# Splitting eight further blocks of the first sweep into rounded and residual parts

## The diff under test

Eight blocks of the first sweep that serve only the first product are split as well ("solo"): s = 6 and 7 in rows 2, 3 and 4, and s = 7 in rows 5 and 6. They are counted among the row's shared blocks, so ScalarE rounds them and VectorE forms their residuals, in the order of the shared ones. The features a of chunks 6 and 7 are rounded in row 1, into the still unused places of features b of these chunks, with their residual beside them; features b of a chunk is written there only after the chunk's last solo block.

```diff
@@ -36,6 +36,8 @@
 EARLY = 2
 SECOND_ORDER = (0, 7, 1, 6, 2, 5, 3, 4)
 FINISH_STEP = 4
+SOLO = ((), (), (6, 7), (6, 7), (6, 7), (7,), (7,), ())
+SOLO_ROUNDED = (6, 7)
 UPPER_AHEAD = (0, 0, 0, 0, 1, 2, 2, 3)
 TILE_SLOTS = 4
 STREAM_BANKS = 3
@@ -68,7 +70,10 @@
     BLOCKS = FIRST + SECOND + THIRD
     SECOND_AT, THIRD_AT = len(FIRST), len(FIRST) + len(SECOND)
     twice = [n < SECOND_AT and s < r for n, (r, s) in enumerate(BLOCKS)]
-    split = {n: m for m, n in enumerate(n for n in range(THIRD_AT) if n >= SECOND_AT or twice[n])}
+
+    solo = [n < SECOND_AT and s in SOLO[r] for n, (r, s) in enumerate(BLOCKS)]
+    last_solo = {s: n for n, (r, s) in enumerate(BLOCKS) if solo[n]}
+    split = {n: m for m, n in enumerate(n for n in range(THIRD_AT) if n >= SECOND_AT or twice[n] or solo[n])}
     split_at = {m: n for n, m in split.items()}
 
 
@@ -209,6 +214,8 @@
         fa_rounded = sem("fa_rounded")
         fa_lo_ready = sem("fa_lo_ready")
         fa_ready = sem("fa_ready")
+        solo_rounded = sem("solo_rounded")
+        solo_ready = sem("solo_ready")
         part_kept = sem("part_kept")
         nbias_ready = sem("nbias_ready")
         tile_in = [sem(f"tile_in{k}") for k in range(K)]
@@ -348,7 +355,7 @@
 
                 if n >= SLOTS:
                     before = n - SLOTS
-                    if before >= THIRD_AT or (before < SECOND_AT and not twice[before]):
+                    if before >= THIRD_AT or (before < SECOND_AT and not (twice[before] or solo[before])):
                         sp.wait_ge(pe_blocks, before + 1)
                     if before < THIRD_AT:
                         sp.wait_ge(dve_blocks, before + 1)
@@ -419,7 +426,8 @@
 
                 s = BLOCKS[n][1]
                 m = split[n]
-                pe.wait_ge(feat_b_ready, s + 2)
+                if not solo[n]:
+                    pe.wait_ge(feat_b_ready, s + 2)
                 pe.wait_ge(hi_ready, m + 1)
                 for k in range(K):
                     for bank, hi, lo, first, final in into:
@@ -487,7 +495,10 @@
                 j = n % GROUPS
                 if r == 0:
                     transposes(s)
-                if twice[n]:
+                if solo[n]:
+                    pe.wait_ge(solo_ready, SOLO_ROUNDED.index(s) + 1)
+                    in_parts(n, ((r % 2, fb_hi_at, fb_lo_at, False, False),))
+                elif twice[n]:
                     pe.wait_ge(fa_ready, s + 1)
                     in_parts(n, ((r % 2, fa_hi_at, fa_lo, False, j == GROUPS - 1),
                                  (BANK_PART + r % 2, fb_hi_at, fb_lo_at, s == 0, s == r - 1)))
@@ -661,6 +672,8 @@
                 for k in range(K):
                     nc.scalar.activation(feat_now[:, k, :], h1[:, c * K + k, :], ACT.Copy, scale=pow_out[:, 1, k:k + 1])
                 act.drain()
+                if c in last_solo:
+                    act.wait_ge(pe_blocks, last_solo[c] + 1)
                 nc.scalar.activation(tiles(feat_b[0], c), feat_now[:, :, :], ACT.Copy).then_inc(h1_ready, 1)
 
             def upper(n):
@@ -683,7 +696,7 @@
                 nc.scalar.activation(cols(h_t, r), psum[:, BANK_PART + r % 2, :], ACT.Copy).then_inc(part_kept, 1)
 
             for r in range(1, CHUNKS):
-                shared = list(range(r * GROUPS + CHUNKS - r, (r + 1) * GROUPS))
+                shared = list(range(r * GROUPS + CHUNKS - r - len(SOLO[r]), (r + 1) * GROUPS))
                 ahead = UPPER_AHEAD[r]
                 for n in shared[:min(ahead, 1)]:
                     upper(n)
@@ -693,6 +706,9 @@
                 for n in shared[1:ahead]:
                     upper(n)
                 features(r - 1)
+                if r == 1:
+                    for s in SOLO_ROUNDED:
+                        nc.scalar.activation(tiles(feat_b[0], s), tiles(feat_a, s), ACT.Copy).then_inc(solo_rounded, 1)
                 for n in shared[ahead:]:
                     upper(n)
 
@@ -973,8 +989,8 @@
             dve.wait_ge(ht_ready, GROUPS)
 
             for r in range(1, CHUNKS):
-                alone = list(range(r * GROUPS, r * GROUPS + CHUNKS - r))
-                shared = list(range(r * GROUPS + CHUNKS - r, (r + 1) * GROUPS))
+                alone = list(range(r * GROUPS, r * GROUPS + CHUNKS - r - len(SOLO[r])))
+                shared = list(range(r * GROUPS + CHUNKS - r - len(SOLO[r]), (r + 1) * GROUPS))
                 mix(r - 1)
                 row_sums(alone[0])
                 if r >= 6:
@@ -1007,6 +1023,12 @@
                         lower_fa(r - 1)
                     if at == 3:
                         finish1_d(r - 1)
+                    if at == 4 and r == 1:
+
+                        for m, s in enumerate(SOLO_ROUNDED):
+                            dve.wait_ge(solo_rounded, m + 1)
+                            nc.vector.tensor_tensor(tiles(feat_b[1], s), tiles(feat_a, s), tiles(feat_b[0], s).bitcast(F32),
+                                                    ALU.subtract).then_inc(solo_ready, 1)
                 fold_sums()
```

## The computation

```python
h = relu(layernorm(x))                          # "features a"
Ap = alpha * A + (1 - alpha) * I
x = x + relu((Ap @ h) / rowsum(Ap) @ W.T + b)   # first layer
h = relu(layernorm(x))
d = 1 / sqrt(rowsum(A))                         # d*h is "features b"
z = leaky_relu(d * (A @ (d * h)) @ W1 + b1, 0.1)
S = exp(-dist(z_i, z_j) / 2), kept for the 4 nearest of each row
out = x + lap_mul(S + A, h) @ W2 + b2           # d' * ((S + A) @ (d' * h))
```

## Where the time went without the edit

| what | before |
|---|---|
| median of 3 (lowest to highest), us | 900.68 (900.67 to 904.14) |
| profiled execution, us / its span, us | 900.24 / 898.3 |
| PE busy | 853.0 us, 95% |
| DVE busy | 653.5 us, 73% |
| ACT busy | 477.2 us, 53% |
| POOL busy | 337.1 us, 38% |
| DMA | 223.38 MB, mean 249 GB/s |

### One profiled run, no edit

The page is one execution under the profiler, slowest core; times in us unless marked ns, Lnnn a source line. Parts: engine busy times, 40 slices in busy tenths (PEclk is TensorE's granted clock), DMA queues, the critical chain, the costliest instruction groups (busy, mean ns, idle before and its releaser), DMA issues. The chain is left out here.

```text
span 898.3 us, 9291 instructions
## 1 busy us (share of the span) xinstructions
PE 853.0 (95%) x3109; PEld 559.7 (62%) x3109; DVE 653.5 (73%) x746; ACT 477.2 (53%) x663; POOL 337.1 (38%) x403
## 2 busy tenths in 40 slices
PE   5999999999999978999798899999999999999994
PEld 2445656767778757777576667777776444444442
DVE  6788988999899977899569999999999400111112
ACT  4321241443435365787699999999996022222222
POOL 4322021120202010000413555565456477777773
PEclk9999999999999999999999999999999999999997
DMA  9877666556473776887843547777787979999982
GB/s 330 318 285 252 249 228 238 205 211 233 147 268 130 263 268 257 328 305 289 296 161 110 190 152 243 211 225 226 222 231 197 305 270 342 335 338 359 352 317 61
DMA packets 55663, 223.38 MB, mean 249 GB/s; under 512 B 7616, under 2 KB 16704, under 8 KB 36672
## 3 DMA queue, kind: packets, MB, share of 16 engines
q1 hardware_dynamic: 43456, 207.63, 65.6%
q0 software_dynamic: 6784, 12.60, 5.2%
q10 hardware_dynamic: 5376, 2.56, 1.0%
HBM read 185.01 MB, written 37.75 MB: 248 GB/s over the span
## 5 line engine op out<-in xcount | busy, mean ns | idle before, releaser
L672 ACT ACTIVATE a_hi<-ring 128x2048 fp32r<-128x2048 f32 x64 | 122.3, 1913 | 130.7 <-PE psum L435 78.4
L414 PE MATMUL psum<-ring,h 128*128 128x512 f32 x384 | 167.1, 592 | 0.0
L894 DVE TENSOR_TENSOR a_lo<-ring,a_hi 128x2048 fp32r<-128x2048 f32 x64 | 147.0, 2301 | 17.5 <-ACT a_hi L672 17.0
L1320 POOL DMA_INDIRECT gathered<-scaled_features,idx_now x128 | 124.2, 970 | 43.8 <-issue 37.5
L747 ACT ACTIVATE rows<-psum,neg_sq 128x1024 f32<-128x1024 f32 x128 | 139.2, 1103 | 1.8 <-PE psum L535 1.4
L888 DVE TENSOR_TENSOR acc<-acc,ring 128x2048 f32<-128x2048 f32 x56 | 129.8, 2318 | 0.6
L414 PE MATMUL psum<-ring,feat_a 128*128 128x512 f32 x288 | 128.7, 599 | 0.0
L414 PEld LDWEIGHTS psum<-ring,h 128*128 128x128 f32 x384 | 72.0, 190 | 86.1 <-issue 86.1
L1222 POOL TENSOR_TENSOR pow_out<-pow_in,neg_half 128x8 f32<-128x8 f32 x8 | 29.0, 3627 | 242.9 <-DVE pow_in L945 242.9
L426 PE MATMUL psum<-a_hi,feat_b_hi 128*128 128x512 f32 x256 | 105.1, 411 | 4.2 <-ACT a_hi L672 2.3
L755 ACT ACTIVATE psum<-z_half 128x1024 f32<-128x1024 f32 x96 | 98.7, 1029 | 13.9 <-PE psum L547 2.5
(11 more groups left out here) (144 smaller groups left out, 1126.6 us busy)
## 6 DMA issues: line engine op xcount, KB each, us to landing
ring<-in_at SPq DMA_DIRECT2D x148, 1024.0 KB, 4.9
early_tiles<-in_at SPq DMA_DIRECT2D x32, 512.0 KB, 5.8
rows_a<-rows SPq DMA_DIRECT2D x32, 512.0 KB, 3.8
rows_b<-rows SPq DMA_DIRECT2D x32, 512.0 KB, 3.6
x_sb<-in_x SPq DMA_DIRECT2D x8, 256.0 KB, 8.3
scaled_features<-h POOLq DMA_DIRECT2D x8, 256.0 KB, 2.9
gathered<-scaled_features,idx_now POOLq DMA_INDIRECT x128, 5.1
out<-out_sb ACTq DMA_DIRECT2D x8, 256.0 KB, 6.3
```

Of the source, the lines that this page charges most:

```text
L414: last = nc.tensor.matmul(psum[:, bank, :], feat[:, s * K + k, :], slot(n)[:, k, :], start=(first and k == 0), stop=(final and k == K - 1))
L672: nc.scalar.activation(a_parts2[0][:, m % 2], slot(n), ACT.Copy).then_inc(hi_ready, 1)
L894: return nc.vector.tensor_tensor(a_parts2[1][:, m % 2], slot(n), a_parts2[0][:, m % 2].bitcast(F32), ALU.subtract)
L1320: nc.gpsimd.indirect_dma_start(out=gathered[at][:, m, :], out_offset=None, in_=u_d, in_offset=bass.IndirectOffsetOnAxis(ap=idx_now[:, at, ...
```

## A guess before measuring

VectorE was to become the pace in the first sweep: 20 us of work plus 13 us of pauses make 33 us, less 7 to 8 us of usable idle time, about 25 us; forecast 925.5 us, range 911 to 938 us.

## Measured

Run time went up by 3.6%.

| | before | after |
|---|---|---|
| median, us (6 runs each, taken together) | 902.22 | 934.62 |
| lowest to highest, us | 900.31 to 906.04 | 933.73 to 937.2 |
| after / before | | 1.0361 (95% interval 1.0335 to 1.0388) |
| profiled execution / its span, us | 900.24 / 898.3 | 937.2 / 935.1 |
| DVE busy | 653.5 us | 670.0 us |

The kernel became 32.4 us slower. First the slices of the page after (23.4 us each), to be held against those of before: the first sweep has new dents in the row of TensorE (PE), and PEclk has a seven and three eights beside them.

A forecast was written before the change was run, and what follows sets the result against it.

The forecast's parts named there:

- TensorE saves about 6 us: First sweep: eight plain blocks of about 3.5 us become solo split blocks of 2.7 us, saving TensorE about 6 us.
- if nothing else stops it: Condition on TensorE's saving of about 6 us over the eight blocks: no other engine holds TensorE up.
- Residuals of 2.29 us each add nearly 20 us to VectorE: First sweep: eight residuals of 2.29 us and two small chunk residuals add near 20 us to VectorE.
- VectorE stands still for 3, 5 and 5 us in rows 2 to 4, 13 in all: Rows 2 to 4: too few row sums remain to fill VectorE's time until the first rounding; about 13 us in all.
- TensorE would come to its first split block of row 3 some 7 us before the block is rounded: Row 3: TensorE reaches its first solo block some 7 us before the rounded block exists.
- The 13 us are all the pauses: rows 5 and 6 add none: First sweep: new VectorE pauses were counted only in rows 2 to 4, about 3, 5 and 5 us.
- 7 to 8 us of VectorE's idle time take up part of it: Rows 2 to 4: of some 11 us idle on VectorE, 7 to 8 us count as usable for the new time.
- The sum, 20 + 13 less 7 to 8, about 25 us: Whole kernel: VectorE's extra work and pauses, less usable idle time, leave about 25 us of slowdown.
- the 33 us before the deduction: First sweep: 20 us of VectorE work plus 13 us of pauses, before usable idle time is taken off.
- VectorE becomes the pace, and its work and its pauses add up: First sweep: VectorE replaces TensorE as pace; 20 us of work and 13 us of pauses make 33 us new time.
- Nothing gives it back later: After the first sweep: the second starts only when the first ends, the last row is unchanged, so no time returns.

## Review

### Why the prediction had the direction and the range right, and the sum only in part

The main cause of the slowdown is the order on ScalarE. The change puts eight blocks more through rounding and residual, in rows 2 to 6 of the first sweep (a row runs from one mixing of alpha, `prod_t`, to the next). TensorE comes to them earlier in the row than to the blocks that were split before. But ScalarE, in its own program order, rounded five of the eight only behind the features of the row before (all of rows 2 and 3, one of row 4), and in rows 5 and 6 the block right after them. Over these rows TensorE waited 25.9 us for roundings, against 0.7 before. With ScalarE's order alone changed, so that these blocks are rounded ahead of the features, the kernel took 917.75 us instead of 934.62: 16.9 of 32.4 us came back, and TensorE's waits for roundings fell to 1.7 us. With that done, making the eight residuals tiny (eight elements each, their product left out) took off 9.7 us more (908.01 us). The remaining 5.6 us over the kernel before were not isolated by a run. That trace has waits of the same kind (3.5 us for a rounding in row 4, 2.2 us for a residual's place in row 3), and 1.9 us at the start of the second sweep that stay open.

Point by point:

- **TensorE saves about 6 us (3.5 us a plain block against 2.7 us).** The prices held: plain matmul records start 0.43 us apart, fp32r ones 0.227 us apart at full clock. But the condition, "if nothing else stops it", did not hold, and the saving never reached the end time. No kernel that was tried came under the one before, not even the one with early rounding and tiny residuals (ratio 1.0062, interval 1.0039 to 1.0084).
- **Residuals of 2.29 us each add nearly 20 us to VectorE.** The price of one held, the total came out lower. In rows 2 to 6, 28 residuals took 63.8 us in the changed kernel and 20 took 46.1 us before, while the row sums got a little shorter (80.0 against 81.5 us). VectorE's busy time grew by 15.3 us in these rows and by 16.5 us in the whole run (653.5 to 670.0). The Trainium skill, page "VectorE: DVE Perf Modes", section "The TRN2 errata — SBUF-src ops pay a fixed extra latency per instruction", has the float32 `tensor_tensor` add at (N + 151) / 0.96 ns, 2291 ns for N = 2048; this trace agrees, with a mean of 2286 ns for the row sums, which are such adds, and the same for the residuals, which are subtractions.
- **VectorE stands still for 3, 5 and 5 us in rows 2 to 4, 13 in all.** Measured: 3.1, 5.1 and 5.1 us. This came out, for the reason given, and so did the step that TensorE would come to its first split block of row 3 some 7 us before the block is rounded (it waited 8.3 us).
- **The 13 us are all the pauses: rows 5 and 6 add none.** This step failed. The forecast looked only for the row sums that fill VectorE's time just behind nbias (its operation that lets ScalarE begin the features) in rows 2 to 4. VectorE waited for roundings 2.9 us in row 5 and 5.3 us in row 6 (1.1 and 0.5 before), and TensorE 5.6 us in row 6. The moved block takes one of the two roundings that were made ahead there, so the block behind it falls behind the features. Row 6 grew by 6.9 us with only one of the eight blocks in it.
- **7 to 8 us of VectorE's idle time take up part of it.** This step failed too. VectorE's busy time in rows 2 to 6 grew from 171.56 to 186.89 us, 15.3 us; its waits for rounded blocks grew from 2.6 to 21.4 us, 18.8 us. Together 34.1 us, and the rows grew by 31.6 us: only some 2.5 us were taken up. Most of the idle time before was waits that stayed (1.5 us for GpSimd's powers in four of the five rows, before and after) and short gaps between operations; the waits for the degrees shrank from 3.2 to 1.1 us.
- **The sum, 20 + 13 less 7 to 8, about 25 us.** Three terms were off: busy time 15.3 us in place of 20, waits 18.8 in place of 13, idle time taken up 2.5 in place of 7 to 8. The first miss cancels part of the other two. That the measured 32.4 us is close to the 33 us before the deduction is partly luck for the same reason.
- **VectorE becomes the pace, and its work and its pauses add up.** As a count of VectorE's time this is nearly true (34.1 us against 31.6), as a cause it is not. With the residuals of the eight blocks cut to eight elements and the late rounding kept, the kernel took 933.0 us, 1.6 us less, which is within the noise. In the changed kernel TensorE, too, ran without a break from the end of its pause to the end of row 3, and came there at 157.1 us, VectorE at 158.4 us. So easing VectorE alone could win little. The residuals were a clear cost only once the pauses were gone, and then 9.7 us.
- **Nothing gives it back later.** Held. The last row of the first sweep grew by 0.3 us and the second sweep up to its first `prod_t` by 0.55 us; nothing behind it got shorter.

TensorE's clock was not in the forecast. It fell to the lower of its two levels in each long pause, and TensorE's busy time in rows 2 to 6 rose by 2.8 us although it had less to do. With matmuls of zeros put into four of the pauses, row 3 ran at full clock and was no shorter, and the kernel took 932.41 us. So the lost clock accounts for about 2 of the 32 us, and even these are not clear of the noise. In the profiled executions 1.9 us of it are row 6's, the one of these rows at whose end VectorE had to wait for TensorE (0.2 us).

### What to carry to other kernels

When work moves from one engine's direct path to a path through a helper, look first at where the helper stands in its own program order at the moment the work is wanted: here ScalarE was idle for 11 us, the last 10 of them with the block at hand, and TensorE still waited 8 us for the rounded block. Where two engines end a stage within one or two microseconds of each other, a saving on one brings next to nothing, and the costs do not add. So test the suspects two by two, since one cut alone would have called the residuals free: with late rounding whole residuals gave 934.6 us and tiny ones 933.0, with early rounding 917.8 and 908.0. Count idle time as usable only after taking off the waits that stay.

### What the runs showed of the hardware

In a pause of TensorE its granted clock fell, and the matmuls behind the pause ran at the lower level for some microseconds. The granted clock in row 3 of the changed kernel, in three stretches (the end of the pause falls at 133.6 us; columns: window, its length, PE busy, clock, DMA share, GB/s):

```profile
125.30:133.50 8.20, 0.05 (x1) 0.80 0.46 169
133.50:138.00 4.50, 4.36 (x12) 0.60 0.00 0
138.00:157.10 19.10, 19.10 (x85) 1.00 0.55 197
```

The starts of matmuls were 0.427 us apart in the slow part and 0.227 us apart later, the two levels of 1.2 and 2.4 GHz. The Trainium skill, page "TensorE: Matmul & The Clock Gate", section "Part 1: The HAM clock gate (the "warmup" mystery)", says that the array's clock is gated to half when TensorE has been idle and released by activity; the trace agrees (0.60 just behind the pause, 1.00 later), and so does the kernel with matmuls of zeros in the pause, which kept 1.00 there.

One difference stays open. In the second sweep the stretch behind its first `prod_t` took 14.46 us before and 16.38 us after, the clock at its start being 1.00 before and 0.72 after. All four experiments had about 16.38 us there as well, whatever was done to the rounding, the residuals or the pauses. No run isolated what these have in common.
